# Attention with four heads on TensorE's four column quarters instead of four key tiles

**Profile.** The page is one execution under the profiler, slowest core; times in us unless marked ns, Lnnn a source line. Parts: engine busy times, 40 slices in busy tenths (PEclk is TensorE's granted clock), DMA queues, the critical chain, the costliest instruction groups (busy, mean ns, idle before and its releaser), DMA issues. The chain is left out here.

```text
span 2652.9 us, 38356 instructions
## 1 busy us (share of the span) xinstructions
PE 2370.1 (89%) x15087; PEld 1347.2 (51%) x15087; DVE 1214.8 (46%) x2496; ACT 1557.2 (59%) x2199; POOL 627.0 (24%) x543
## 2 busy tenths in 40 slices
PE   8699999999999999998788659999499889839998
PEld 4333333333333333333777548888245555528997
DVE  5312222222222222223656636655477777565564
ACT  4389999999999999996432125544222222115554
POOL 0000000000000000000133445766244443433443
PEclk9889999999999999998899779999799989959999
DMA  5463333334333334302100125565300000032442
GB/s 197 151 79 48 49 49 48 49 48 49 48 49 49 48 49 48 49 1 93 69 25 24 56 65 144 133 154 117 80 17 17 17 25 24 33 115 70 111 123 37
DMA packets 107284, 176.18 MB, mean 66 GB/s; under 512 B 18776, under 2 KB 80728, under 8 KB 104024
## 3 DMA queue, kind: packets, MB, share of 16 engines
q1 hardware_dynamic: 87064, 145.61, 25.9%
q0 software_dynamic: 19968, 27.96, 6.0%
q10 hardware_dynamic: 64, 0.07, 0.0%
HBM read 123.96 MB, written 49.18 MB: 65 GB/s over the span
## 5 line engine op out<-in xcount | busy, mean ns | idle before, releaser
L592 ACT ACTIVATE att_ring<-att_scores 128x1024 f32<-128x1024 f32 x896 | 864.3, 1037 | 80.5 <-PE att_scores L655 58.9
L655 PE MATMUL att_scores<-att_qs,att_ks 49*128 49x512 f32 (+3 forms) x2304 | 482.0, 450 | 24.9 <-DMA att_ks<-att_one_row 16.5
L655 PEld LDWEIGHTS att_scores<-att_qs,att_ks 49*128 49x128 f32 x2304 | 209.3, 185 | 563.8 <-ACT att_ring L592 431.9
L680 PE MATMUL att_psO<-att_ring,att_vs 128*32 128x512 f32 x3584 | 478.7, 606 | 2.2
L604 DVE TENSOR_TENSOR att_diag<-att_diag,const_tri 128x256 f32<-128x256 f32 x256 | 104.7, 420 | 599.5 <-ACT att_diag L592 599.5
L735 POOL COPY att_vs<-values_vall 128x544 f32<-128x544 f32 x16 | 10.7, 668 | 971.5 <-PE att_psO L680 971.1
L592 ACT ACTIVATE att_diag<-att_scores 128x1024 f32<-128x1024 f32 (+1 forms) x256 | 171.0, 728 | 22.9 <-PE att_psO L680 16.1
L680 PE MATMUL att_psO<-att_diag,att_vs 128*32 128x384 f32 (+3 forms) x1024 | 144.4, 446 | 0.0
L2072 POOL TENSOR_TENSOR lin_spread<-lin_qsT,const_head 128x1024 f32<-128x1024 f32 x64 | 120.2, 1900 | 71.7 <-issue 36.5
L680 PEld LDWEIGHTS att_psO<-att_ring,att_vs 128*32 128x32 f32 x3584 | 71.2, 108 | 127.3 <-issue 95.4
L2384 PE MATMUL lin_psA<-lin_spread,lin_kexp 128*128 128x512 f32 x256 | 131.4, 640 | 4.4 <-POOL lin_spread L2072 1.2
(11 more groups left out here) (362 smaller groups left out, 3578.9 us busy)
## 6 DMA issues: line engine op xcount, KB each, us to landing
att_qs<-qparts_dram SPq DMA_DIRECT2D x90, 256.0 KB, 9.6
att_ks<-kparts_dram SPq DMA_DIRECT2D x90, 256.0 KB, 20.0
experts_w<-L_ffn_w SPq DMA_DIRECT2D x16, 1024.0 KB, 7.2
qparts_dram<-qkv_part SPq DMA_DIRECT2D x16, 512.0 KB, 4.3
kparts_dram<-qkv_part SPq DMA_DIRECT2D x16, 512.0 KB, 5.0
first_o<-L_ffn_Wg SPq DMA_DIRECT2D x16, 512.0 KB, 3.8
first_o<-L_ffn_Wu SPq DMA_DIRECT2D x16, 512.0 KB, 4.8
first_o<-L_ffn_Wd SPq DMA_DIRECT2D x16, 512.0 KB, 6.6
```

Of the source, the lines that this page charges most:

```text
L592: nc.scalar.activation(dst, flat(scores[step % BUFS])[:, 0:dst.shape[1]], ACT.Exp).then_inc(p_ok, 1)
L655: ins = t.matmul(flat(scores[(NB * h + u) % BUFS])[:, at:at + GW - q0], ks[h % NSTK][half:half + SROWS + 1, kt * P:(kt + 1) * P], qs[h % N ...
L680: ins = t.matmul(psO[n % 2][32 * c:32 * c + 32, GW - p.shape[1]:], vs[h % 2][:, GT * kg + c, :], p, start=m in STARTS and (qb > 0 or c == ...
```

**Starting point.**

- median time of three runs: 2654.3 us
- the profiled execution, time and span: 2654.72 us, 2652.9 us
- PE (TensorE) busy, whole span: 2370.1 us, 89%
- ACT (ScalarE) busy: 1557.2 us, 59%
- DVE (VectorE) busy: 1214.8 us, 46%
- exponentials of 128x1024 into the ring (896 of them): 864.3 us busy, 1037 ns each
- first scores of the attention, last products: at 133.5 us, at about 1234 us
- idle time of ACT from 300 to 1200 us, waiting for PE scores (L655) and for products (L680): 43.1 us, 29.4 us

**Reference program.**

```python
def _L0_attn_ref(query, key, value, in_proj_weight, out_proj_weight):
    qkv = jnp.einsum('bte,fe->btf', query, in_proj_weight).reshape(b, t, 3, H, D)   # t = 4096, H = 16, D = 16
    q, k, v = ...
    q = q / math.sqrt(D)
    scores = jnp.einsum('bhqd,bhkd->bhqk', q, k)
    scores = jnp.where(causal[None, None], scores, -jnp.inf)
    attn = jax.nn.softmax(scores, axis=-1)
    out = jnp.einsum('bhqk,bhkd->bhqd', attn, v)
    ...
x = x + _L0_attn_ref(_layernorm(x), ...)
x = x + _L0_ffn_ref(...)
x = x + _L1_attn_ref(...)
x = x + _L1_ffn_ref(...)
```

**Patch.** A unit is now one key tile by 512 queries (fewer where the mask cuts) for four heads. A step is two heads of a unit, or all four where a unit is at most 256 queries wide. The two row halves hold two different heads, and the two stacks together four; each head stands in one row half only. The products of the four heads go to the four column quarters, with 17 columns of the values as weights, read from where the projection stored them. Each head's result is complete in its quarter, so a query block of four heads is copied, transposed and divided at once. The probabilities go to one of four slots of 2048 columns, those of masked tiles too, and the tiles that the mask cuts come first in a block. The stacks are loaded in blocks of 512 columns, 24 DMAs a block, and a block is overwritten for the next four heads after its own query block is done. The diff, cut:

```diff
-RING = 3 * GT
-DIAG_AT = (0, GW, 2 * GW, 2 * GW - P)
-DIAG_W = 2 * GW + 2 * P
-DIAG_TILES = ((0, 1, 3), (2,))
...
+QUAD = P // 32
+NG = H // QUAD
+SLOTS = 4
+SLOT = QUAD * GW
+
+
+def group_units():
+
+    units = []
+    for qb in reversed(range(QB)):
+        units += [(qb, GT * qb + m) for m in range(GT)]
+        units += [(qb, kt) for kt in reversed(range(GT * qb))]
+    return units
+
+
+UNITS = [(g,) + u for g in range(NG) for u in group_units()]
+NP = len(UNITS)
+
+
+def diag_of(i):
+
+    _, qb, kt = UNITS[i]
+    return kt - GT * qb if kt >= GT * qb else None
+
+
+def width(i):
+
+    return GW - P * (diag_of(i) or 0)
...
+def step_list():
+
+    steps = []
+    for i in range(NP):
+        both = width(i) <= GW // 2
+        steps += [(i, (0, 1, 2, 3))] if both else [(i, (0, 1)), (i, (2, 3))]
+    return steps
+
+
+STEPS = step_list()
+NB = len(STEPS)
+LAST_STEP = {i: u for u, (i, _) in enumerate(STEPS)}
+DIAGS = [i for i in range(NP) if diag_of(i) is not None]
...
+def place_of(i, c):
+
+    return width(i) * (c if width(i) > GW // 2 else (0, 2, 1, 3)[c])
...
+    for u in range(1, NB + 1):
+        while True:
+            due = turns and (turns[0][0] < u or u == NB or nxt < NP and BLOCK_OF[nxt] == turns[0][1] + 2)
+            late = ready(u) and LAST_STEP[nxt] < u - 3
+            fresh = ready(u) and (u - at > 1 or late or u == NB)
+            small = ready(u) and diag_of(nxt) == GT - 1 and at == u
+            if due and (not ready(u) or BLOCK_OF[nxt] == turns[0][1] + 2 or u == NB):
+                beside[u].append(("T", turns.pop(0)[1]))
+            elif (fresh and at != u) or small or (u == NB and nxt < NP):
+                beside[u].append(("V", nxt))
+                if nxt == FINAL_UNIT[BLOCK_OF[nxt]]:
+                    turns.append((u + 2, BLOCK_OF[nxt]))
+                nxt, at = nxt + 1, u
...
-        ring = pool.sb("ring", [P, RING * GW])
-        diag = [pool.sb(f"diag{n}", [P, DIAG_W]) for n in range(2)]
...
-            for step in range(NB * H):
+            for step, (i, heads) in enumerate(STEPS):
+                w = width(i) * len(heads) // 2
                 act.wait_ge(psS_ok, step + 1)
-                if last_use(step) is not None:
-                    act.wait_ge(p_free, NP + last_use(step) + 1)
-                dst = region(*divmod(step, NB))
-                nc.scalar.activation(dst, flat(scores[step % BUFS])[:, 0:dst.shape[1]], ACT.Exp).then_inc(p_ok, 1)
+                if i >= SLOTS:
+                    act.wait_ge(p_free, i - SLOTS + 1)
+                at = place_of(i, heads[0])
+                dst, src = slot(i)[:, at:at + 2 * w], scores[step % BUFS][:, :, 0:w]
+                if w == GW:
+                    src = src.rearrange("p a q -> p (a q)")
+                else:
+                    dst = dst.rearrange("p (a q) -> p a q", q=w)
+                nc.scalar.activation(dst, src, ACT.Exp).then_inc(p_ok, 1)
...
-                two = blocks[:, 7:9, :] if part else blocks[:, 0:5:GW // P, :]
-                v.tensor_tensor(two, two, tri.unsqueeze(1).to_broadcast([P, 2, P]), ALU.mult).then_inc(masked, 1)
...
+            def mask(i):
+
+                dve.wait_ge(p_ok, LAST_STEP[i] + 1)
+                corners = slot(i)[:, 0:QUAD * width(i)].rearrange("p (c q) -> p c q", q=width(i))[:, :, 0:P]
+                v.tensor_tensor(corners, corners, tri.unsqueeze(1).to_broadcast([P, QUAD, P]), ALU.mult).then_inc(masked, 1)
+
+            def copy(b):
+
+                dve.wait_ge(p_free, FINAL_UNIT[b] + 1)
+                if b >= 2:
+                    dve.wait_ge(turned, b - 1)
+                v.tensor_copy(osb[b % 2][:, :], psO[b % 2][:, :]).then_inc(o_ok, 1)
+
+            def divide(b):
+
+                g, qb = BLOCKS[b]
+                dve.wait_ge(turned, b + 1)
+                sums = psO[b % 2][:, :].rearrange("p (t c d) -> p t c d", t=GT, d=32)
+                v.reciprocal(recips[:, :, :], sums[:, :, :, D]).then_inc(recip_ok, 1)
+                dve.wait_ge(recip_ok, b + 1)
+                v.tensor_tensor(o[:, qb * GT:(qb + 1) * GT, g * QUAD * D:(g + 1) * QUAD * D].rearrange("p t (c d) -> p t c d", d=D),
+                                sums[:, :, :, 0:D], recips[:, :, :].unsqueeze(3).to_broadcast([P, GT, QUAD, D]),
+                                ALU.mult).then_inc(o_free, 1)
+                dve.wait_ge(o_free, b + 1)
...
+            for r in range(2):
+                v.memset(psO[r][:, :], 0.0).then_inc(zeroed, 1)
...
+            def score(step):
+                i, heads = STEPS[step]
+                g, qb, kt = UNITS[i]
+                fresh = step == 0 or STEPS[step - 1][0] != i
+                if fresh and qb == QB - 1 and (kt == GT * qb or kt % GT == GT - 1 and kt < GT * qb):
+                    pe.wait_ge(block_in[kt // GT], BLOCK * (g + 1))
+                if step >= BUFS:
+                    pe.wait_ge(p_ok, step + 1 - BUFS)
+                q0 = GW - width(i)
+                for c in heads:
+                    half, at = HALVES[c % 2], (c // 2) * width(i) if len(heads) == QUAD else 0
+                    ins = t.matmul(scores[step % BUFS][:, c % 2, at:at + width(i)],
+                                   ks[c // 2][half:half + SROWS + 1, kt * P:(kt + 1) * P],
+                                   qs[c // 2][half:half + SROWS + 1, qb * GW + q0:(qb + 1) * GW], start=True, stop=True,
                                    tile_position=(half, 0))
                 ins.then_inc(psS_ok, 1)
 
-            def values(h, m):
-                _, qb, kg = PRODUCTS[m]
-                n = QB - 1 - qb
-                if m == 0:
-                    pe.wait_ge(v_in, h + 1)
-                if m in STARTS:
-                    pe.wait_ge(o_free, QB * h + n + 1)
-                if kg == qb:
-                    pe.wait_ge(masked, 2 * QB * h + 2 * n + 2)
-                    operands = [diag[n % 2][:, DIAG_AT[c]:DIAG_AT[c] + GW - P * c] for c in range(GT)]
+            def values(i):
+                g, qb, kt = UNITS[i]
+                b, w = BLOCK_OF[i], width(i)
+                if i == FIRST_UNIT[b]:
+                    if b < 2:
+                        pe.wait_ge(zeroed, b + 1)
+                    else:
+                        pe.wait_ge(o_free, b - 1)
+                if i in MASK_OF:
+                    pe.wait_ge(masked, MASK_OF[i] + 1)
                 else:
-                    made = [u for u in range(NB) if not is_diag(u) and (qb, GT * kg + GT - 1) in STEPS[u][0]][0]
-                    pe.wait_ge(p_ok, NB * h + made + 1)
-                    place = [(TILES * h + PLACE[(qb, GT * kg + c)]) % RING for c in range(GT)]
-                    operands = [ring[:, f * GW:(f + 1) * GW] for f in place]
-                if qb == 0:
-                    for c in range(1, GT):
-                        t.matmul(psO[n % 2][32 * c:32 * c + 32, :], none[:, :], operands[0], start=True, stop=False, tile_position=(0, 32 * c))
-                for c, p in enumerate(operands):
-                    ins = t.matmul(psO[n % 2][32 * c:32 * c + 32, GW - p.shape[1]:], vs[h % 2][:, GT * kg + c, :], p,
-                                   start=m in STARTS and (qb > 0 or c == 0), stop=m in ENDS, tile_position=(0, 32 * c))
+                    pe.wait_ge(p_ok, LAST_STEP[i] + 1)
+                for c in range(QUAD):
+                    ins = t.matmul(psO[b % 2][32 * c:32 * c + D + 1, GW - w:], vall[:, kt, QUAD * g + c, :],
+                                   slot(i)[:, place_of(i, c):place_of(i, c) + w],
+                                   start=i == FIRST_UNIT[b], stop=i == FINAL_UNIT[b], tile_position=(0, 32 * c))
                 ins.then_inc(p_free, 1)
 
-            def turn(h, n):
-                pe.wait_ge(o_ok, QB * h + n + 1)
+            def turn(b):
...
         def bounded_sync(sp):
-            def body(h, i, j, last):
-                if not (isinstance(h, int) and h + NSTK - 1 >= H):
-                    sp.wait_ge(p_free, NP + NP * h)
-                    load(sp, h + NSTK - 1, (j + NSTK - 1) % NSTK)
-
-            rolled(sp, body)
+            for b in range(len(BLOCKS) - QB):
+                g, qb = BLOCKS[b]
+                sp.wait_ge(psS_ok, LAST_STEP[FINAL_UNIT[b]] + 1)
+                load_block(sp, g + 1, qb)
 
         def bounded_gpsimd(pool_eng):
-            def body(h, i, j, last):
-                if not last:
-                    pool_eng.wait_ge(p_free, NP + NP * h)
-                    head_values(h + 1, (j + 1) % 2)
-
-            rolled(pool_eng, body)
-            pool_eng.wait_ge(v_in, H)
+            pass
...
+        def load_block(sp, g, qb):
+
+            t0, t1 = qb * GW, (qb + 1) * GW
+            for dst, parts, order in ((ks, kparts, K_PARTS), (qs, qparts, Q_PARTS)):
+                for c in range(QUAD):
+                    h, half = QUAD * g + c, HALVES[c % 2]
+                    for n, part in enumerate(order):
+                        sp.dma_start(dst[c // 2][half + n * D:half + (n + 1) * D, t0:t1].bitcast(F32),
```

(156 more changed lines are left out.)

8 lines of the change are left out of this document (removed).

**Predicted.** The prediction took the unoverlapped attention, with ScalarE and TensorE nearly even, to bound the kernel. 117 us less there, against 34 us of first-load stall where the present start loses 6 us, gave net 89 us: 2565 us, range 2538 to 2608 us.

**Outcome.** The edit saved 3.2% of the run time.

The changed kernel takes 2570.0 us (median of four runs, 2565.4 to 2570.4 us) against 2654.3 us; the ratio is 0.9681 with a 95% interval of 0.9668 to 0.9695, that is 84 us or 3.2% less. The profiled executions lie 89 us apart (2565.4 against 2654.7 us); the other three runs of the changed kernel took 2569.8 to 2570.4 us, and what the last 5 us are no trace shows.

A forecast was written before the change was run, and what follows sets the result against it.

The forecast's parts named there:

- What bounds the stage: Attention: ScalarE needs 1.82 us per two steps, TensorE 1.66 us; with fewer transposes ScalarE should set the pace with few gaps.
- 64 and 8: Exponentials in one head of the kernel before, claimed to take 60.3 us without a gap, though the head lasts 68.46 us.
- The steady gain: Attention stage: four heads take 241 us, the stage 963 us against 1,095 us; with 15 us left for gaps, 117 us less.
- gaps in the whole stage: Gaps between exponentials that stay in the attention after the change, allowed 15 us.
- The masked part of a block: Six masked steps of a query block, at 0.85 ns a column, were to take 4.6 us.
- The start: First loads: SyncE needs 12.6 us a block against 7.3 us of exponentials, some 34 us of stall; the present start loses 6 us.
- The longer ring: Buffer of probabilities in the attention: the change makes it longer, named beside the fewer transposes without a size of its own.
- The way to a slower kernel: Products with 17 weight columns no longer side by side: a unit over 4 us on TensorE, about 3,500 us; slower had chance 0.05.

**Why the prediction was right.**

The main cause: before, ScalarE's exponentials and TensorE's matmuls in the attention were nearly even, and TensorE's extra work at the end of each of 128 query blocks (four transposes, masked products) left gaps in the exponentials. With four heads a block there are 32 such ends, and nearly all the gaps are gone. The attention gained 114 us by this and by what else the new layout drops; a slower start took some 30 us back, and 84 us stayed.

How much of it is shown: the kernel before with only three quarters of the transposes left out took 2592.4 us against 2653.9 us, 61 us less for some 58 us of TensorE's time. With the masked products narrowed as well it was 73 us less, and with a longer ring of probabilities on top 83.5 us. These are 83.5 us of the 114 us; that the whole program gained 84 us too is a coincidence. VectorE's work was left as it was in these kernels, so the 83.5 us do not come from VectorE's load, which the change halves (99 us busy from 300 to 1050 us against 199 us before).

Point by point:

- **What bounds the stage.** The prediction said that ScalarE needs 0.91 us for 1024 columns, that TensorE has 0.16 us of slack in two such steps, and that the gaps are TensorE's. In the changed kernel the same exponentials follow one another every 0.917 us, and ScalarE is busy for 99.5% of the stretch from 300 to 1050 us (745.9 us) against 91.8% before (688.6 us). The prediction's 60.3 us for a head without a gap hold for 56 full exponentials and eight pairs of 1.17 us; "64 and 8" are the exponentials of 1024 and of 256 columns. The page "ScalarE: Activation LUTs" of the Trainium skill (section "What ACT_TABLE_LOAD costs") gives 186 ns + 0.833 ns a column and an overlap of about 93 ns in a sequence, which makes an estimate of 1.04 us for one and 0.95 us in a row. The trace agrees on one (1037 ns) and has slightly less in a row, 0.917 us.
- **The steady gain.** The prediction had 241 us for four heads and 15 us for gaps in the whole stage, which make 978 us. Four heads took 245.3 us in the trace, 981 us for the stage, against 16 x 68.46 us (one head) before, so 114 us less instead of 117 us. The terms were off in opposite directions, so that the sum fits better than its parts. The gaps that stay are at most one of 0.17 us in a query block, seven in four heads and 28 x 0.17 = 5 us in all, 10 us less than supposed. The 896 full exponentials cost 0.917 and not 0.91 us, 6 us more. The masked part of a block costs 4.8 us and not 4.6 us ((245.28 - 224 x 0.917 - 7 x 0.17) / 8), another 7 us more.
- **The start.** Issuing 24 DMAs a block was to stall the first query block by 34 us, with 6 us lost at the start already before. SyncE took 5.5 to 7.7 us for twelve issues and 94 us for all 192, near the 100 us supposed. The stretch of exponentials is 1012.7 us long, 31.6 us more than 981 us, and loading the keys of all blocks ahead of the queries won 31.5 us (2538.5 us). Before, the stage was 1097.5 us long, only 2 us above sixteen ordinary heads: some of the idle time at its start an ordinary head has too, and 68.46 us holds it already. By the lengths of the stage the gain is 114 - 31.6 + 2.1 = 85 us. The prediction left out that the first exponential comes 3.6 us earlier (130.7 against 134.4 us), which makes 88 us at the end of the attention. The profiled executions differ by 89 us, the medians by 84 us, and the prediction said 89 us; to a few us this is luck.
- **The longer ring** was named in passing as a help. It deserved a term. In the kernel before, a ring of sixteen tiles alone gave 24 us, and 10 us beside the other edits. In the changed kernel the fourth slot of 2048 columns for probabilities is a condition: with three slots it took 2637.9 us, 68 of the 84 us lost, because the masked tiles share the slots and their products come late behind the transposes. Nor is the room larger than before: four slots have 8192 columns, the old ring and the two buffers of masked tiles had 8704.
- **The way to a slower kernel** was that products with 17 weight columns run one after another. They do not: eight product instructions took 1.05 us, as with 32 columns (1.07 us). The page "TensorEngine Tiling (Array Packing)" of the Trainium skill (section "Available Configurations") lists 128x32 as four tiles, and the trace agrees: four products of 17 columns run side by side.

What stays open: the kernel before with all three edits still needs 252.8 us for four heads, 7.5 us more than the changed one, 30 us in the whole attention. Its trace has gaps at the small blocks between heads, which come four times as often there, and TensorE waits there 0.88 us in a head, by the order of the rows for VectorE's sum of an earlier block. No run tested how much of the 30 us these are. The changed kernel also needs no sum over four parts on VectorE and no copy of the values on GpSimd, and it loads fewer bytes (its DMA engines are busy 9% of the time from 300 to 1050 us, 37% before); no run took one of these alone.

**What to carry to other kernels.**

Where two engines are nearly even, add up what the second one must do at the end of each block, and count the ends: a fixed piece of 0.6 us on TensorE, left out 96 times, gave back its full length, although TensorE needed a tenth less than ScalarE in the full steps (1.66 against 1.82 us). When buffers are merged, count the places in columns and follow the latest release at the block's boundary, not the average: one slot less cost 68 us while long blocks ran without a gap. And when a load is cut into small DMAs, put the issues in the order in which the data is wanted; here the order alone was worth 31.5 us.

**What the runs showed of the hardware.**

- A SyncE issue of a DMA of 16 rows costs 0.45 to 0.72 us here, and the length of the rows sets it little: 5.5 to 7.7 us for twelve with rows of 2 KB at the start of the changed kernel; before, 6.63 us for twelve with rows of 14 and 16 KB, 4.29 us for six with rows of 10 KB and 2.73 us for six with rows of 16 KB. It is mostly the number of DMAs that sets the time of the queue.
- At the start of the changed kernel TensorE's granted clock is 0.73 on average from 120 to 220 us, where it waits for loads much of the time (0.50, its lower level of 1.2 GHz, up to 140 us), and 1.00 (2.4 GHz) from 220 us on.
- With three slots, where TensorE is stopped for some 1 us at each block, the clock is 0.94 to 1.00 in stretches of 100 us. The falls are short: 0.71 and 0.61 in the two stretches of 5 us from 280 to 290 us, 0.50 from 365 to 370 us. ScalarE's longer waits for scores (0.7 and 1.05 us) stand there, while its waits of 1.62 us for a product also come where the clock is 1.00. All waits for scores from 225 us on are 15.9 us of idle time, so by this estimate some 16 us of the 68 us at most are the clock's there. The profiled execution, 2648.4 us, has a mean clock of 0.923; the three others, 2635.7 to 2637.9 us, have 0.930 to 0.931.
